# Segment sums of a graph kernel: a DVE scan over transposed rows in place of match matrices

## The chip, the cores and the metric

The kernel runs on one core of a Trainium2 chip. The metric is the time of one execution in microseconds of device time, median of several runs. Five engines work side by side: TensorE (PE), VectorE (DVE), ScalarE (ACT), GpSimd (POOL) and SyncE (SP), which here only issues transfers.

## The reference

A graph of 50,000 nodes (128 features) and 25,000 edges sorted by destination passes two residual layers, each followed by a layer norm. What matters here is the first layer's two rounds of messages and the second layer's sums of edge features:

```python
def scatter_mean(x_t, src, dst, n):
    agg = segment_sum(x_t[src], dst, n)
    deg = segment_sum(ones_like(dst), dst, n)
    return agg / clip(deg, 1.0)[:, None]

x_t = scatter_mean(x0 @ W1 + b1, src, dst, n)
x   = relu(layer_norm(x_t, g1, be1))
x_t = scatter_mean(x @ W2 + b2, src, dst, n)
x   = relu(layer_norm(x + x_t, g2, be2))
x0  = layernorm(x0 + (x @ Wo + bo + x0))
e_aggr = segment_sum(edge_attr, dst, n) / max(cnt, 1.0)
h = batch_norm(concat([x0, e_aggr, u[batch]]) @ V1 + c1)
out = layernorm(x0 + relu(h) @ V2 + c2)
```

## The kernel before

Only nodes with an incoming edge need the message rounds, so both are done by edge slot, in 49 groups of 512 slots (`GE`), each group 4 tiles (`TG`) of 128. A slot holds the sum over all edges of its destination up to and including its own, and the last slot of a destination holds the whole sum. There are five parts, each a block of its own with all engines meeting at its end.

**The prologue** loads and sorts out indices, and computes the degree of each slot. `first` becomes the position at which each slot's destination began: a running maximum by doubling steps (`running_max`, L367 to L375) along 98 rows of 256 slots, then, over two trips through PE, the same along the 98 row ends, and the difference of the positions. `deg` (L439) is that degree.

**Stage A** is the first message round. Each engine runs its own loop over the groups, in a fixed order written out by hand in its `body`, `NB` = 4 buffers deep. SP loads for group n+3 the row of 513 destinations, broadcast over all 128 partitions (`load_rows`, L464), and the source indices and degrees. POOL issues for group n+3 four indirect gathers of `x` rows (`gather`, L500), 128 rows each, which wait until the sums of group n-1 have read that buffer, and then multiplies the normed rows of group n-3 by g1 (`scale_z`, L640). DVE compares the destination row with each partition's own destination (S, a match matrix, L475) and with the last destination before the tile (Q, L476). PE's `sums` (L659) multiplies the gathered rows by S: that transposes them and sums them by destination within a tile. DVE's `carry` (L484) adds, tile after tile, the last column of the tile before where Q says that it is the same destination. PE's `look_up` (L671) searches the slots that belong to source nodes, `product` (L682, L683) multiplies by W1; DVE takes statistics (`stats`, L778), `moments`, `variance`, `rstd` (r, nmr), adds be1 to the rows of group n-3 (`shift_z`, L772, which needs POOL's multiply) and counts (`count`, L806); ACT compares, normalizes and applies the relu; SP stores. SP also writes 23 fills of 1904 KB for the table of stage B.

**Stage B** is the second round: POOL gathers x1 rows for group n+3 (L500) and then scatters finished rows of group n-3 with 4 indirect transfers (`scatter`, L512). Edge features are summed in the same way in a second PSUM tile (`eT`).

**Stage C** takes moments over all nodes, **stage D** computes the dense layers.

The order on DVE in stage A, which the change rewrites:

```python
def body(t):
    chain(*t, between=lambda j: staged(GROUPS, lambda *m: stats(*m, j), t, -1))
    staged(GROUPS, find_sums, t, -1)
    staged(GROUPS, moments, t, -1)
    staged(GROUPS, find_hits, t, -1)
    staged(GROUPS, variance, t, -1)
    staged(GROUPS, match_up, t, 2)
    staged(GROUPS, find_slots, t, -1)
    staged(GROUPS, rstd, t, -1)
    staged(GROUPS, shift_z, t, -3)
    staged(GROUPS, find_end, t, -1)
    count(*t)
```

## Time and profile before

| | |
|---|---|
| median of 3 runs | 1706.61 us (1704.63 to 1709.2) |
| profiled execution: its time | 1702.62 us |
| profiled execution: its span | 1700.8 us |
| mean granted TensorE clock | 0.88 of full |
| busy: PE, DVE, ACT, POOL | 85%, 81%, 65%, 46% |
| prologue, to the first gather | 0 to 35.6 us |
| stage A | 35.6 to 377 us, its last gather issued at 340.2 us |
| stage B | 377 to about 903 us, its last scatter issued at 900.3 us |
| stage C | about 903 to 1135.5 us |
| stage D | 1135.5 to 1700.8 us |

The profile describes one execution. A group of instructions has its busy time, the mean length of one, and the idle time of the engine just ahead of it with what ended it ("issue" is time in which the engine waited for nothing that the profile shows). In a timeline each row has its start, its length, the engine, the line and what is written from what. Busy shares are means over stages that have different limits.

### The profile page before, as it was taken

The page shows a single profiled execution, that of the slowest core. Times are in us where ns is not written, and L with a number is a line of the kernel's source. Part 1 is how long each engine was busy: PE and PEld are TensorE (multiplying, and loading weights), DVE is VectorE, ACT ScalarE, POOL GpSimd, SP SyncE. Part 2 cuts the span into 40 slices and gives each one's busy share as a digit, 9 for nine tenths or more (in the row PEclk, how much of TensorE's full clock was granted, in tenths as well). Part 3 has the DMA queues.
Part 4 walks back from the last instruction along what each step waited for, and adds up shares of the span by engine and source line. Part 5 has one row for each costly group of instructions (what it writes and reads, how often), then busy time and mean ns, then how long its engine had stood idle before and what let it go on. Part 6 is the DMA issues. An engine that isn't in the chain of part 4 may idle for free. (4 is left out here: it accounts for less than half of the span.)

```text
span 1700.8 us, 40638 instructions
## 1 busy us (share of the span) xinstructions
PE 1445.6 (85%) x9758; PEld 1311.8 (77%) x9758; DVE 1369.2 (81%) x5829; ACT 1109.3 (65%) x3112; POOL 780.4 (46%) x733
## 2 busy tenths in 40 slices
PE   0899998958988888888873888859999999999998
PEld 0777777747877777777762776749999999999998
DVE  5699999967866666666655999948999999999997
ACT  0477777753544444444444999937887888888887
POOL 2788888827777777777771000001222222222221
PEclk9967777758978878888876999979999999999999
DMA  3689999947655555555417999934544454454441
GB/s 81 226 304 300 305 321 303 302 131 162 147 132 130 131 128 128 127 128 126 121 63 268 351 346 348 352 111 156 179 174 173 177 178 173 176 181 182 176 174 59
DMA packets 184499, 328.59 MB, mean 193 GB/s; under 512 B 48080, under 2 KB 103489, under 8 KB 181487
## 3 DMA queue, kind: packets, MB, share of 16 engines
q1 hardware_dynamic: 150254, 258.25, 44.8%
q0 software_dynamic: 21952, 43.39, 11.1%
q10 hardware_dynamic: 12244, 26.41, 4.0%
q8 instruction: 18, 0.29, 0.1%
q14 instruction: 31, 0.25, 0.0%
HBM read 226.90 MB, written 106.07 MB: 196 GB/s over the span
## 5 line engine op out<-in xcount | busy, mean ns | idle before, releaser
L1496 POOL TENSOR_TENSOR hb_d<-F_d,c_bc 128x640 f32<-128x640 f32 (+1 forms) x79 | 121.5, 1538 | 663.1 <-DVE F_d L1610 663.1
L512 POOL DMA_INDIRECT y_e_by_node<-ye_b,pidx_b x196 | 206.0, 1051 | 63.3 <-issue 57.8
L500 POOL DMA_INDIRECT xg_a<-in_x,idx_a x196 | 196.8, 1004 | 70.6 <-issue 51.5
L500 POOL DMA_INDIRECT xg_b<-x_by_slot,idx_b x196 | 189.9, 969 | 71.9 <-issue 62.4
L1556 ACT ACTIVATE aH_d<-psH_d,bn_shift,bn_scale 128x320 f32<-128x320 f32 x314 | 182.5, 613 | 61.1 <-ACT o_d L1579 37.5
L1340 PE MATMUL psG<-H_c 128*128 128x225 f32 (+1 forms) x782 | 170.7, 365 | 58.7 <-ACT H_c L1311 58.5
L1340 PEld LDWEIGHTS psG<-H_c 128*128 128x128 f32 (+1 forms) x782 | 143.0, 190 | 86.3 <-ACT H_c L1311 56.7
L1538 PE MATMUL psO_d<-v,aH_d 128*128 128x128 f32 x1564 | 193.7, 279 | 1.1 <-ACT aH_d L1556 1.1
L1538 PEld LDWEIGHTS psO_d<-v,aH_d 128*128 128x128 f32 x1564 | 189.3, 191 | 1.6 <-issue 1.2
L1579 ACT ACTIVATE o_d<-v_d,nmr_d,r_d 128x128 f32<-128x128 f32 x391 | 159.3, 482 | 40.7 <-DVE nmr_d L1652 40.7
L1070 ACT ACTIVATE em_b<-psT_b,rdeg_last 128x96 f32<-128x96 f32 x196 | 69.3, 353 | 164.5 <-DMA y_e_by_node<-ye_b,pidx_b 151.8
L1311 ACT ACTIVATE H_c<-H_c,h_s,h_r 128x128 f32<-128x128 f32 x391 | 158.6, 481 | 0.0
L682 PE MATMUL psZ_a<-w,aT_a 128*128 128x128 f32 x392 | 123.1, 406 | 21.1 <-DVE aT_a L484 21.1
L982 PE MATMUL psA_b<-S_b,xg_b 128*128 128x128 f32 x392 | 97.2, 339 | 36.3 <-DMA xg_b<-x_by_slot,idx_b 27.2
L701 ACT ACTIVATE z_a<-psZ_a,nmr_a,r_a 128x128 f32<-128x128 f32 x196 | 73.7, 456 | 69.7 <-DVE nmr_a L799 62.4
L1610 DVE TENSOR_SCALAR F_d<-F_d,h_r,h_s 128x128 f32<-128x128 f32 x391 | 107.4, 342 | 11.5 <-DVE F_d L1605 11.1
L1521 PE MATMUL psH_d<-hT_hi_d,vx_hi 128*128 128x320 f32 x314 | 111.1, 354 | 3.2 <-DVE eT_lo_d L1623 2.9
L982 PEld LDWEIGHTS psA_b<-S_b,xg_b 128*128 128x128 f32 x392 | 79.6, 252 | 39.7 <-issue 38.4
L1014 PE MATMUL psT_b<-ye_b,em_b 128*96 128x96 f32 x392 | 53.8, 292 | 65.7 <-DVE e_gram L1170 65.5
L682 PEld LDWEIGHTS psZ_a<-w,aT_a 128*128 128x128 f32 x392 | 78.8, 250 | 37.6 <-DVE aT_a L484 18.4
L659 PE MATMUL psA_a<-S_a,xg_a 128*128 128x128 f32 x392 | 82.9, 377 | 20.7 <-DMA xg_a<-in_x,idx_a 14.7
L1014 PEld LDWEIGHTS psT_b<-ye_b,em_b 128*96 128x96 f32 x392 | 45.7, 197 | 70.7 <-ACT ye_b L1072 65.6
(221 smaller groups left out, 4391.3 us busy)
## 6 DMA issues: line engine op xcount, KB each, us to landing
y_e_by_node<-fill_ye SPq DMA_DIRECT2D x23, 1904.0 KB
F_c<-y_e_by_node SPq DMA_DIRECT2D x78, 560.0 KB, 4.6
F_d<-y_e_by_node SPq DMA_DIRECT2D x78, 560.0 KB, 3.9
xb_c<-in_x SPq DMA_DIRECT2D x78, 320.0 KB, 3.3
xb_d<-in_x SPq DMA_DIRECT2D x78, 320.0 KB, 2.9
out<-o_d ACTq DMA_DIRECT2D x78, 320.0 KB, 2.2
drow_a<-dst_sorted SPq DMA_DIRECT2D x49, 256.5 KB, 4.7
drow_b<-dst_sorted SPq DMA_DIRECT2D x49, 256.5 KB, 3.6
```

The lines of the kernel that those rows point to most:

```text
L500: pool.indirect_dma_start(rows[b][:, j, :], None, table, bass.IndirectOffsetOnAxis(ap=idx[b][:, j:j + 1], axis=0)).then_inc(gat[b], 16)
L512: pool.indirect_dma_start(table, bass.IndirectOffsetOnAxis(ap=idx[b][:, j:j + 1], axis=0), rows[b][:, j, :], None, bounds_check=top, oob_i ...
L682: pe.matmul(o, aT[b][:, j, :], w1[:, :], start=True, stop=False)
L982: pe.matmul(psA[b % 2][:, j * P:(j + 1) * P], xg[b][:, j, :], S[b][:, j, :], start=True, stop=True)
L1311: last = act.activation(h0, h0, ACT.Identity, bias=h0_s[0:pr, bass.ds(n * BR + j, 1)], scale=h0_r[0:pr, bass.ds(n * BR + j, 1)])
L1340: last = pe.matmul(psG[:, 0:FW], H0[b][0:pr, j, 0:D], H0[b][0:pr, j, :], start=first, stop=end)
L1496: pool.tensor_tensor(hb[b][0:pr, 0:rr, :], F[b][0:pr, 0:rr, 0:D], bc(c2_bc[0:pr, :], pr, rr), ALU.add).then_inc(hb_done, 1)
L1521: pe.matmul(psH[k][:, 0:w], vx_hi[:, half], hT_hi[b % 2][:, cols], start=True, stop=False)
L1538: last = pe.matmul(psO[0:pr, j * D:(j + 1) * D], aH[b % 2][:, k, j * P:j * P + pr], v2[:, k, :], start=(k == 0), stop=(k == 1))
L1556: act.activation(aH[b % 2][:, k, cols], psH[k][:, 0:w], ACT.Relu, bias=bn_shift[:, k:k + 1], scale=bn_scale[:, k:k + 1]).then_inc(a_done, 1)
L1579: last = act.activation(o[b][0:pr, j, :], v[b][0:pr, j, :], ACT.Identity, bias=nmr[b][0:pr, j:j + 1], scale=r[b][0:pr, j:j + 1])
L1610: last = dve.tensor_scalar(h0, h0, h0_r[0:pr, bass.ds(n * BR + j, 1)], h0_s[0:pr, bass.ds(n * BR + j, 1)], ALU.mult, ALU.add)
```

## The change

Two things are done in another way.

The sums. PE now only transposes the gathered rows (`pe.transpose` against the identity, one pass in place of a matmul by S), so that slots lie along the free axis, and one DVE `tensor_tensor_scan` of 512 elements per partition does state = same × state + value, where `same` is 1 if a slot has the destination of the slot before. It starts from the last column of the group before. `same` is one byte per slot, computed once in the prologue, stored to memory, and loaded per group with a broadcast of 512 bytes over the partitions. S, Q and the destination row are gone, and with them `match_up` and its semaphore.

The degrees. The doubling steps are replaced by scans that count: one along each row, one along the 98 row ends, one along each row with the count before it.

```diff
--- before.py
+++ after.py
@@ prologue, DVE
-                    step(dve.tensor_tensor(same[:, :], dst_t[:, :], prv_t[:, :], ALU.is_equal))
-                    step(dve.tensor_tensor(first[1][:, :], same[:, :], pos[:, :], ALU.mult))
-                    step(dve.tensor_tensor(first[0][:, :], pos[:, :], first[1][:, :], ALU.subtract))
-                    k = running_max(first, 2 * P)
...
+                    step(dve.tensor_tensor(again_p[:, :], dst_t[:, :], prv_t[:, :], ALU.is_equal))
+                    dve.tensor_copy(same_u[:, :], again_p[:, :]).then_inc(same_ok, 1)
+                    dve.wait_ge(ones_ok, 1)
+                    step(dve.tensor_tensor_scan(in_row[:, :], again_p[:, :], ones_t[:, :], 0.0, ALU.mult, ALU.add))
+                    dve.tensor_copy(ends[:, 1:2], in_row[:, 2 * P - 1:2 * P])
+                    step(dve.scalar_tensor_tensor(ends[:, 0:1], in_row[:, 2 * P - 1:2 * P], 2 * P - 0.5,
+                                                  again_p[:, 0:1], ALU.is_ge, ALU.mult))
                     dve.sem_inc(runs_ok, 1)
 
                     dve.wait_ge(runs_t, 1)
-                    dve.memset(firstT[0][:, 0:1], 0.0)
-                    step(dve.tensor_copy(firstT[0][:, 1:TQ], ps_t[0:1, P:P + TQ - 1]))
-                    k = running_max(firstT, TQ)
+                    dve.memset(before_T[:, 0:1], 0.0)
+                    step(dve.tensor_copy(whole_T[:, :], ps_t[0:1, P:P + TQ]))
+                    step(dve.tensor_tensor_scan(before_T[:, 1:TQ + 1], whole_T[:, :], ps_t[0:1, 2 * P:2 * P + TQ],
+                                                0.0, ALU.mult, ALU.add))
...
+                    dve.tensor_tensor_scan(deg[:, :], again_p[:, :], ones_t[:, :], before_c[:, :], ALU.mult, ALU.add
+                                           ).then_inc(deg_ok, 1)
@@ prologue, SP
+                    sp.wait_ge(same_ok, 1)
+                    sp.dma_start(same_s.rearrange("(q n) -> q n", n=2 * P), same_u[:, :]).then_inc(same_kept, 16)
@@ prologue, PE and DVE
-                    for k, t in enumerate((src_f, dst_f, put_f)):
+                    for k, t in enumerate((src_f, put_f)):
...
-                    for k, t in enumerate((src_idx, dst_col, put_idx)):
+                    for k, t in enumerate((src_idx, put_idx)):
@@ helpers
-            eng.dma_start(drow[b][:, :], dst_s[bass.ds(n * GE, GE + 1)].rearrange("(o n) -> o n", o=1)
-                          .to_broadcast([P, GE + 1])).then_inc(row_in[b], 16)
...
-            wait(dve, done, TG * n + j)
-            dve.scalar_tensor_tensor(sums[b][0:parts, j, :], Q[b][0:parts, j, :], prev,
-                                         psum[0:parts, j * P:(j + 1) * P], ALU.mult, ALU.add
...
+        def segment_sums(dve, sums, same, row_in, psum, done, parts, n, b, f):
+
+            dve.wait_ge(row_in[b], 16 * f)
+            wait(dve, done, n)
+            hold(dve)
+            dve.tensor_tensor_scan(sums[b][0:parts, :], same[b][0:parts, :], psum[0:parts, :],
+                                   sums[b - 1][0:parts, GE - 1:GE], ALU.mult, ALU.add).then_inc(done, 1)
@@ stage A, PE
-                        pe.wait_ge(match, n + 1)
                         pe.wait_ge(gat[b], 64 * f)
-                        wait(pe, aT_done, TG * (n - 1))
-                        for j in range(TG):
-                            last = pe.matmul(psA[b % 2][:, j * P:(j + 1) * P], xg[b][:, j, :], S[b][:, j, :],
-                                             start=True, stop=True)
+                        wait(pe, aT_done, n - 1)
+                        for j in range(TG):
+                            last = pe.transpose(psA[b % 2][:, j * P:(j + 1) * P], xg[b][:, j, :], ident[:, :])
@@ stage A, DVE
                     def body(t):
-                        chain(*t, between=lambda j: staged(GROUPS, lambda *m: stats(*m, j), t, -1))
+                        chain(*t)
+                        staged(GROUPS, stats, t, -1)
...
-                        staged(GROUPS, match_up, t, 2)
@@ stage B, PE
-                            pe.matmul(psA[b % 2][:, j * P:(j + 1) * P], xg[b][:, j, :], S[b][:, j, :],
-                                      start=True, stop=True)
-                            last = pe.matmul(psE[b % 2][0:DE, j * P:(j + 1) * P], eg[b][:, j, :], S[b][:, j, :],
-                                             start=True, stop=True)
+                            pe.transpose(psA[b % 2][:, j * P:(j + 1) * P], xg[b][:, j, :], ident[:, :])
+                            last = pe.transpose(psE[b % 2][0:DE, j * P:(j + 1) * P], eg[b][:, j, :], ident[:, :])
@@ stage B, DVE
-                        a = carry(dve, aT, Q, psA[b % 2], aT_done, P, n, b)
-                        e = carry(dve, eT, Q, psE[b % 2], eT_done, DE, n, b)
-                        for j in range(TG):
-                            a(j)
-                            e(j)
+                        segment_sums(dve, aT, same, row_in, psA[b % 2], aT_done, P, n, b, f)
+                        segment_sums(dve, eT, same, row_in, psE[b % 2], eT_done, DE, n, b, f)
```

What this does to the order on DVE in stage A, just behind the loop, where the rows stand without the loop's register work. Before (aT are the sums with carry, st the statistics, z the rows that POOL has multiplied, S and Q the match matrices of group n+2):

```order
L484 SCALAR_TENSOR_TENSOR aT_a<-Q_a,aT_a,psA_a 128x128
L778 BN_STATS st_a<-psZ_a 128x6
L816 SCALAR_TENSOR_TENSOR hit_a<-n_le_a,n_sg_a 128x4
L821 SCALAR_TENSOR_TENSOR slots_a<-n_le_a,psV_a 128x2 x2
L786 BN_AGGR mv_a<-st_a 128x2 x4
L828 TENSOR_SCALAR hit_a<-hit_a 128x4
L792 TENSOR_TENSOR var_a<-mv_a,de 128x4
L475 TENSOR_TENSOR S_a<-drow_a,dst_col 128x512
L476 TENSOR_TENSOR Q_a<-drow_a 128x512
L832 TENSOR_TENSOR slots_a<-slots_a,hit_a 128x4
L797 RECIPROCAL r_a<-var_a 128x4
L799 SCALAR_TENSOR_TENSOR nmr_a<-mv_a,r_a 128x4
```

The first two rows stand four times in turn there. Now (the scan is listed as a SCALAR_TENSOR_TENSOR of 512 columns):

```order
L470 SCALAR_TENSOR_TENSOR aT_a<-same_a,aT_a,psA_a 128x512
L749 BN_STATS st_a<-psZ_a 128x6 x4
L786 SCALAR_TENSOR_TENSOR hit_a<-n_le_a,n_sg_a 128x4
L791 SCALAR_TENSOR_TENSOR slots_a<-n_le_a,psV_a 128x2 x2
L756 BN_AGGR mv_a<-st_a 128x2 x4
L798 TENSOR_SCALAR hit_a<-hit_a 128x4
L762 TENSOR_TENSOR var_a<-mv_a,de 128x4
L802 TENSOR_TENSOR slots_a<-slots_a,hit_a 128x4
L767 RECIPROCAL r_a<-var_a 128x4
L769 SCALAR_TENSOR_TENSOR nmr_a<-mv_a,r_a 128x4
L743 TENSOR_TENSOR z_a<-z_a,be_bc 128x512
L807 TENSOR_SCALAR x_idx<-slots_a 128x4
```

The carry no longer alternates with the statistics of the group before: all of a group's sums are done ahead of them, and the two full-width comparisons have left.

DVE in stage B, ahead of its loop, before:

```order
L1149 TENSOR_TENSOR ye_b<-psY_b,bo_bc 128x4x128
L1154 RECIPROCAL r_b<-var_b 128x4
L1156 SCALAR_TENSOR_TENSOR nmr_b<-mv_b,r_b 128x4
L1170 TENSOR_TENSOR e_gram<-psT_b,e_gram 96x97
L475 TENSOR_TENSOR S_b<-drow_b,dst_col 128x512
L476 TENSOR_TENSOR Q_b<-drow_b 128x512
```

and now, with the sums that follow:

```order
L1103 TENSOR_TENSOR ye_b<-psY_b,bo_bc 128x4x128
L1108 RECIPROCAL r_b<-var_b 128x4
L1110 SCALAR_TENSOR_TENSOR nmr_b<-mv_b,r_b 128x4
L1123 TENSOR_TENSOR e_gram<-psT_b,e_gram 96x97
L44 UNCONDITIONAL_BRANCH
L44 ISA
L22 REGISTER_ALU
L467 ISA
L470 SCALAR_TENSOR_TENSOR aT_b<-same_b,aT_b,psA_b 128x512
L470 SCALAR_TENSOR_TENSOR eT_b<-same_b,eT_b,psE_b 96x512
```

Two comparisons and eight carries of a group have become two scans; POOL's order is unchanged in both stages.

## Rows read from the trace of the kernel before

**Rows 1.** Busy time by stage: stage A to its last gather, stage B.

```profile
core 0: us, PE busy (x) PEld busy (x) DVE busy (x) ACT busy (x) POOL busy (x), PEclk, DMA share, GB/s
...
35.50:343.00 307.50, 272.54 (x1655) 219.25 (x1655) 276.83 (x1438) 217.92 (x761) 253.05 (x240) 0.77 0.89 294
...
377.00:900.50 523.50, 424.00 (x2940) 380.95 (x2940) 343.40 (x1326) 228.95 (x784) 395.92 (x392) 0.82 0.51 127
```

**Rows 2.** Timeline of POOL in stage A, one group and the next.

```profile
251.12 1.28 POOL L640 TENSOR_TENSOR z_a<-z_a,g_bc 128x512 f32<-128x512 f32 x1
252.56 0.99 POOL L500 DMA_INDIRECT xg_a<-in_x,idx_a  x1 [0.16 <-issue]
...
257.43 1.27 POOL L640 TENSOR_TENSOR z_a<-z_a,g_bc 128x512 f32<-128x512 f32 x1
...
340.21 2.51 POOL L640 TENSOR_TENSOR z_a<-z_a,g_bc 128x512 f32<-128x512 f32 x2
```

**Rows 3.** POOL's indirect issues by line: min/median/max in ns.

```profile
L512 POOL DMA_INDIRECT y_e_by_node<-ye_b,pidx_b x196: 983/992/1518, 418.4 to 899.3; - x196
...
L500 POOL DMA_INDIRECT xg_a<-in_x,idx_a x196: 940/947/1457, 35.6 to 339.3; - x196
L500 POOL DMA_INDIRECT xg_b<-x_by_slot,idx_b x196: 938/947/2289, 378.1 to 859.2; - x196
```

**Rows 4.** POOL's groups in stage B: busy us, mean ns, idle before.

```profile
L512 POOL DMA_INDIRECT y_e_by_node<-ye_b,pidx_b x196 | 206.0, 1051 | 63.3 <-issue 57.8 <-ACT idx_b L492 4.9 <-DMA y_e_by_node<-ye_b,pidx_b 0.3
L500 POOL DMA_INDIRECT xg_b<-x_by_slot,idx_b x196 | 189.9, 969 | 71.9 <-issue 62.4 <-ACT idx_b L492 9.2 <-PE psE_b L984 0.3
```

**Rows 5.** Timeline in stage B: POOL's issues among DVE's operations, at two places.

```profile
440.62 0.69 DVE L476 TENSOR_TENSOR Q_b<-drow_b 128x512 f32<-128x512 int32 x1
440.78 1.41 POOL L512 DMA_INDIRECT y_e_by_node<-ye_b,pidx_b  x1 [0.30 <-issue]
...
442.26 0.34 DVE L484 SCALAR_TENSOR_TENSOR aT_b<-Q_b,aT_b,psA_b 128x128 f32<-128x128 f32 x1
442.49 0.99 POOL L512 DMA_INDIRECT y_e_by_node<-ye_b,pidx_b  x1 [0.30 <-issue]
...
848.96 0.94 POOL L500 DMA_INDIRECT xg_b<-x_by_slot,idx_b  x1 [0.30 <-issue]
...
849.05 0.69 DVE L475 TENSOR_TENSOR S_b<-drow_b,dst_col 128x512 f32<-128x512 int32 x1
```

**Rows 6.** Timeline in stage A and its tail: the step that adds be1, and its neighbours.

```profile
255.61 0.68 DVE L772 TENSOR_TENSOR z_a<-z_a,be_bc 128x512 f32<-128x512 f32 x1
...
352.59 0.34 DVE L484 SCALAR_TENSOR_TENSOR aT_a<-Q_a,aT_a,psA_a 128x128 f32<-128x128 f32 x1
...
357.75 0.35 DVE L484 SCALAR_TENSOR_TENSOR aT_a<-Q_a,aT_a,psA_a 128x128 f32<-128x128 f32 x1
...
367.88 1.31 POOL L640 TENSOR_TENSOR z_a<-z_a,g_bc 128x512 f32<-128x512 f32 x1 [3.39 <-ACT z_a L701]
...
369.23 0.69 DVE L772 TENSOR_TENSOR z_a<-z_a,be_bc 128x512 f32<-128x512 f32 x1 [1.16 <-POOL z_a L640]
```

**Rows 7.** Timeline of the prologue on DVE: ends of the degree chain, a reciprocal.

```profile
19.27 0.42 DVE L421 TENSOR_TENSOR same<-dst_t,prv_t 98x256 f32<-98x256 int32 x1
...
25.28 0.06 DVE L429 MEMSET firstT<- 1x1 f32 x1 [0.58 <-PE ps_t L347]
...
28.90 0.43 DVE L439 SCALAR_TENSOR_TENSOR deg<-first,pos 98x256 f32<-98x256 f32 x1
...
30.49 1.38 DVE L449 RECIPROCAL rdeg<-degc 128x196 f32<-128x196 f32 x1
```

**Rows 8.** Timeline of PE at its lower level: match products of stage A, transposes of stage B.

```profile
249.43 2.08 PE L659 MATMUL psA_a<-S_a,xg_a 128*128 128x128 f32 x8
...
256.74 2.08 PE L659 MATMUL psA_a<-S_a,xg_a 128*128 128x128 f32 x8
...
599.82 1.06 PE L1025 MATMUL psX_b<-ident,n_b 128*128 128x128 f32 x4
```

156 lines of the change are left out of this document (56 added, 100 removed).

## The prediction

> **What bounds the kernel now.** I read the stage table first. In stage A [rows 1] PE and DVE are busy for about 90% of 307.5 us, POOL for 253 us, and the DMA engines for 0.89 of it: four candidates. The timeline of POOL decides. Between two indirect issues it always has 0.30 us without a record, and behind its multiply 0.16 us [rows 2]. Written out, a group of stage A is 1.28 (multiply) + 0.16 + 0.99 + 3 × 0.95 + 3 × 0.30 + 0.02 = 6.20 us of POOL. The multiplies at 257.43 and 340.21 are 13 groups apart: 6.37 us for each. So POOL has no free time there, and the 0.17 us over the sum is in issues that took longer than the median of 0.947 us [rows 3]. Stage B is the same: 392 issues are busy for 395.9 us and have 135.2 us of idle time ahead of them [rows 4], of which 391 × 0.30 = 117.3 are the fixed gaps and about 9 lie before the first; 8.9 us are left. **POOL's instruction stream bounds stage A to 343 us and all of stage B.** DVE (343 of 523.5 us busy) and PE (424) have room in B.
>
> So what DVE and PE save counts only where POOL feels it. The place is this [rows 5]: Q starts at 440.62 and ends at 441.31; the scatter that POOL started at 440.78 takes 1.41 us, 0.42 over its median. It behaves as if it had to wait until Q was over: 441.31 − 440.78 − 0.14 = 0.39. Taken over all issues (end of a comparison, or of the addition L772, minus the issue's start, minus 0.14) the rule gives 7.4 us for the 42 issues of steady stage A that it touches, where they took 7.7 over the median, and 12.2 us for 44 in stage B, where they took 12.2. Two kinds of row limit it. The carry L484 runs across the start of the scatter at 442.49, which takes 0.99, the median: an operation with one input in SBUF and one in PSUM does not delay. And S, starting 0.09 us after the gather at 848.96, delays nothing (0.94): only an operation that is already running does. Here the Trainium skill speaks (SBUF — State Buffer, Who interferes with whom): two SBUF inputs on DVE contend with a GpSimd instruction that reads SBUF, whichever comes first holding the port for its whole instruction, and one SBUF input does not. The trace agrees on the inputs and on the holding by DVE; that POOL holds it for its whole instruction no row shows, since S started inside the gather and was not stretched (0.69).
>
> **The change, part by part.**
>
> *Prologue.* The degree chain goes from 19.27 to 29.33: 10.06 us [rows 7]. The new one: comparison 0.42, copy to bytes at most 0.43, scan of 256 about 0.6, two small steps 0.3, trip over PE 0.58, small copy and scan of 98 0.6, trip and copy 0.5, scan 0.6: 4.0 us. With the transposes and copies of the destination columns gone (some 0.5) the prologue is 6.5 us shorter (5.5 to 7.5). Its new store of 25 KB goes out on SP while DVE works on, and the store of the degrees leaves later than it. POOL's first gather moves with it: −6.5.
>
> *The scan.* No row shows one. Below it is not cheaper than one pass over 512 columns (L772, 0.69); above, the slowest DVE operation here, the reciprocal, takes 1.38 us for 196 columns, so 3.6 for 512. I take 1.1, about the four steps of 0.26 that it replaces in stage A and that do the same arithmetic. The Trainium skill (DVE: opcode table, instruction layouts, handler registers and perf-mode slots, Datapath and trigger behaviour) says that the built-in scan runs at half throughput, from which I estimate 1.07 us plus overhead; the sum would be the same by it.
>
> *Stage A, DVE.* A round without S and Q took 5.16 us in the tail (352.59 to 357.75) [rows 6]. With the scan for the carries it is about 5.2, against POOL's 6.2 or more. So DVE gets 1 us ahead per group until something holds it, and that is L772: the rows of group n−3 have to be multiplied by POOL first. Before, it came 4.49 us after the start of that multiply (251.12, 255.61) [rows 2, 6]. After, DVE will stand waiting for it, and start 0.04 us after its end, as it did when it had waited (367.88 + 1.31, then 369.23) [rows 6]. POOL's next gather starts 0.16 us after that same end. **So L772 is already running when the gather starts, in every group**, and by the rule the gather waits 0.69 + 0.04 − 0.16 − 0.14 = 0.43 us. S and Q no longer delay, but L772, which did not before, now does: 6.20 + 0.43 = 6.63 us per group against 6.37. Over the 42 groups from the first multiply to the 43rd: +11. Ends: −7 if L772 never delays (42 × −0.17), +13 if it starts right at the gather.
>
> *Stage A, PE and DMA.* The products by S are 8 passes in 2.08 us, transposes 4 in 1.06 [rows 8], at the lower of PE's two levels, 1.2 GHz (over the stage it was granted 0.77 of 2.4 GHz, a mix of both [rows 1]). Its round at this level was 7.3 us (249.43 to 256.74) and becomes 6.3, under POOL's 6.63. No gain, no loss. The destination row falls from 256.5 to 64 KB per group; nothing waited for it in the steady stage: 0.
>
> *Tail of A.* From the 43rd multiply to the first gather of B it is 37.9 us (340.21 to 378.1) [rows 2, 3]. DVE was 4.5 us behind POOL there and will be 1.3 behind: −3.2. The four rounds after that are DVE's and PE's, at 5.2 to 6.3 us; 5.2 to 6.0 before. I take −2.5 in all (0 to −5).
>
> *Stage B.* No two-input operation of any length is left on DVE. Issues at their medians: scatters 206.0 − 196 × 0.992 = 11.6 us less, gathers 189.9 − 196 × 0.947 = 4.3 less, together 15.9; S and Q account for 12.2 to 13.5 of it by the rule; I take −14. Of the 8.9 us of loose gaps two of about 1.8 us come early, at 404 and 411 us, where POOL waits for sums: −1.5. B: −15.5 (−12 to −20). The two scans (2.2 us) replace eight carries (2.1) and lie in DVE's free time. A PE that falls to its lower level is covered by the same free time as now. Stages C and D are not touched.
>
> Sum: −6.5 + 11 − 2.5 − 15.5 = **−13.5 us**. Against the profiled execution (1702.6, its span 1700.8) that gives 1689.1. The median of the runs is 4 us above the profiled one: 1706.6 − 13.5 = **1693**.
>
> **Rivals.**
> 1. *L772 does not delay the gathers in A*: PE or ACT hold DVE back more than I think, or its start falls behind the gather's by a tenth of a microsecond. For it: the window is only 0.16 us wide, and the waking time of 0.04 rests on one row. Then A gives −7 instead of +11: −31.5, **1675**. Chance 0.26.
> 2. *Slower: the scan itself holds POOL's port.* A scan of 1.1 us that POOL's issues meet at random catches 8 × 2.2 / 10.2 = 1.7 issues per group in B, each for half of (1.1 − 0.14): 0.8 us, 49 × 0.8 = +39; in A 0.67 of them, 0.3 us, +13. Total −13.5 + 52 = +39, **1745**; locked in a luckier position, from 1712 on. It decides from 0.14 us per group of A and B. Against it: L484 has the same operands in the same memories and delays nothing [rows 5]. 0.08.
> 3. *The scan is slow.* DVE's round in A is 4.1 us and the scan; the total is worse than before once that passes 6.37 + 24.5 / 42 = 6.95, so from 2.8 us on. At 3.6, A is 7.7 us per group, +56, and B becomes DVE's too: about **1790**. 0.05.
> 4. *POOL does not get faster in B*, because the long issues come from something else that only keeps step with S and Q. Then −6.5 + 11 − 2.5 − 1.5: **1707**, no change. 0.07.
>
> My own forecast has 0.54, its own range 1684 to 1701.
>
> **How the numbers follow.** About 0.3% (5 us) is what a measurement of this kernel can tell from no change. The forecast and rival 1 hold 0.80, and rival 1 wholly lies below 1701. Faster: 0.26 and nearly all of 0.54, 0.78. Same: rival 4 and the edge of the forecast, 0.10. Slower: 0.12. The range takes in rival 1 with its spread at the low end and reaches to rival 4 above: 1668 to 1706.
>
> **What would show it.** First gather at about 29 us. In stage A, L772 starting 0.04 us behind the end of POOL's multiply, the first gather after it at about 1.4 us and the others at 0.95, and groups 6.6 us apart; rival 1 shows 6.2. In stage B, issues at 0.99 and 0.95, groups at 10.2 us against 10.55. The scan near 1.1 us. I am wrong if an issue of POOL is long while only a scan runs, if DVE rather than POOL has no free time in A, or if POOL's issues in B keep a mean over 1.03 us.

## The result, and the profile after

The changed kernel took **1688.5 us** (median of four runs, 1684.4 to 1693.0). The kernel before took 1705.6 us beside it. The ratio is 0.990, 95% interval 0.9874 to 0.9926. The forecast was 1693, with a range of 1668 to 1706, and faster at 0.78. The profiled run of the changed kernel took 1693.0 us (its span is 1691.1), against 1702.6 (1700.8) before: 9.7 us less in the spans, where the sum of the prediction had 13.5. These two profiles make the change look small: the one of the changed kernel is of the slowest of its four runs, the one before of a run below all four of the kernel before (1703.0 to 1709.2).

The stages of the changed kernel, in the columns of [rows 1]:

```profile
core 0: us, PE busy (x) PEld busy (x) DVE busy (x) ACT busy (x) POOL busy (x), PEclk, DMA share, GB/s
29.40:337.00 307.60, 284.67 (x1467) 216.49 (x1467) 273.01 (x1201) 221.81 (x760) 253.49 (x238) 0.60 0.78 263
373.00:893.30 520.30, 406.78 (x2548) 357.79 (x2548) 298.05 (x931) 228.61 (x782) 383.21 (x392) 0.74 0.43 109
```

Stage A (29.4 to 337) keeps DVE busy for 273 us although S and Q are gone from it. Stage B has 45 us less DVE work. In both the granted clock of PE is lower than in [rows 1], 0.60 and 0.74 where 0.77 and 0.82 stood.

The lines of POOL and of the scan (minimum/median/maximum in ns), which answer to [rows 3]:

```profile
L496 POOL DMA_INDIRECT y_e_by_node<-ye_b,pidx_b x196: 982/992/1024, 418.0 to 892.2; - x196
...
L484 POOL DMA_INDIRECT xg_a<-in_x,idx_a x196: 940/945/1365, 29.4 to 336.1; - x196
L484 POOL DMA_INDIRECT xg_b<-x_by_slot,idx_b x196: 938/947/990, 373.6 to 848.2; - x196
...
L470 DVE TENSOR_TENSOR_SCAN aT_a<-same_a,aT_a,psA_a x49: 1264/1276/1280, 38.1 to 353.1; 128x512 f32<-128x512 uint8 x49
L470 DVE TENSOR_TENSOR_SCAN aT_b<-same_b,aT_b,psA_b x49: 1267/1280/1282, 384.3 to 858.6; 128x512 f32<-128x512 uint8 x49
L470 DVE TENSOR_TENSOR_SCAN eT_b<-same_b,eT_b,psE_b x49: 1248/1251/1253, 385.5 to 859.8; 96x512 f32<-96x512 uint8 x49
```

No issue of stage B is long any more: maxima of 1024 and 990 ns, where they were 1518 and 2289. In stage A there is still a maximum of 1365. A scan takes 1.28 us, not 1.1. The groups of POOL in stage B (busy, mean, idle before), which answer to [rows 4]:

```profile
L496 POOL DMA_INDIRECT y_e_by_node<-ye_b,pidx_b x196 | 195.7, 998 | 67.5 <-issue 63.9 <-ACT idx_b L476 3.4 <-DMA y_e_by_node<-ye_b,pidx_b 0.3
L484 POOL DMA_INDIRECT xg_b<-x_by_slot,idx_b x196 | 187.6, 957 | 77.7 <-issue 68.2 <-ACT idx_b L476 8.9 <-DVE ye_b L1103 0.6
```

They are busy for 10.3 and 2.3 us less, but idle for 10.0 us more (145.2 against 135.2). That is the first riddle. Where those 10 us lie is seen in the timeline of POOL, and beside it what PE does in the ramp of stage B:

```profile
390.81 0.45 PE L945 MATMUL psA_b<-ident,xg_b 128*128 128x128 f32 x1 [6.68 <-DMA xg_b<-x_by_slot,idx_b]
...
394.26 0.80 PE L956 MATMUL psZ_b<-w,aT_b 128*128 128x128 f32 x2
...
402.31 0.94 POOL L484 DMA_INDIRECT xg_b<-x_by_slot,idx_b  x1 [3.99 <-issue]
...
410.29 0.49 PE L956 MATMUL psZ_b<-w,aT_b 128*128 128x128 f32 x2
...
412.99 0.94 POOL L484 DMA_INDIRECT xg_b<-x_by_slot,idx_b  x1 [5.98 <-issue]
...
883.16 0.98 POOL L496 DMA_INDIRECT y_e_by_node<-ye_b,pidx_b  x1 [8.11 <-issue]
```

Three gaps (4.0, 6.0, 8.1 us) stand where the kernel before had 1.95, 2.24 and 3.9. Between the first two a pair of products by w goes from 0.80 to 0.49 us: until about 409 us PE runs at its lower level, 1.2 GHz.

The second riddle is stage A. Two groups of it, POOL and DVE together ([rows 2] and [rows 6] before):

```profile
252.37 1.58 DVE L786 SCALAR_TENSOR_TENSOR hit_a<-n_le_a,n_sg_a 128x4 f32<-128x4 f32 x1
...
252.65 1.27 POOL L621 TENSOR_TENSOR z_a<-z_a,g_bc 128x512 f32<-128x512 f32 x1
...
255.37 0.94 POOL L484 DMA_INDIRECT xg_a<-in_x,idx_a  x1 [0.30 <-issue]
255.40 0.70 DVE L743 TENSOR_TENSOR z_a<-z_a,be_bc 128x512 f32<-128x512 f32 x1
...
258.82 1.28 POOL L621 TENSOR_TENSOR z_a<-z_a,g_bc 128x512 f32<-128x512 f32 x1
...
259.15 0.99 DVE L786 SCALAR_TENSOR_TENSOR hit_a<-n_le_a,n_sg_a 128x4 f32<-128x4 f32 x1
...
260.26 0.98 POOL L484 DMA_INDIRECT xg_a<-in_x,idx_a  x1 [0.16 <-issue]
...
261.41 0.69 DVE L743 TENSOR_TENSOR z_a<-z_a,be_bc 128x512 f32<-128x512 f32 x1
...
261.56 1.35 POOL L484 DMA_INDIRECT xg_a<-in_x,idx_a  x1 [0.30 <-issue]
```

L743 is the addition of be1 (L772 before). L786, `hit`, is a small step of the search (it adds n_le and n_sg, four columns, both in SBUF); in the profiled execution before it took 0.163 us. Here it lasts until POOL's multiply is over: 252.37 + 1.58 = 253.95 against 252.65 + 1.27 = 253.92, and 259.15 + 0.99 = 260.14 against 258.82 + 1.28 = 260.10. By its record `hit` starts about 0.28 us ahead of the multiply in 31 of the 42 groups (252.37 against 252.65), more than its own length, and is held all the same; so the rows do not show which of the two came first. What stands behind it on DVE starts after that, so L743 comes 1.3 to 1.5 us behind the multiply's end, not 0.04. It then runs as the *second* gather starts: 261.41 + 0.69 − 261.56 − 0.14 = 0.40 us, the 1.35 us of the row. In one group of four it starts just behind that gather (255.40 against 255.37) and delays nothing. So three groups take 6.6 us and one 6.2; from the first multiply (64.39) to the 43rd (337.04) it is 6.49 us per group.

In the prologue the degree chain now goes from 18.97 to 23.17, 4.2 us ([rows 7]: 10.06):

```profile
18.97 0.42 DVE L418 TENSOR_TENSOR again_p<-dst_t,prv_t 98x256 f32<-98x256 int32 x1
...
19.63 0.68 DVE L421 TENSOR_TENSOR_SCAN in_row<-again_p,ones_t 98x256 f32<-98x256 f32 x1
...
22.42 0.75 DVE L436 TENSOR_TENSOR_SCAN deg<-again_p,before_c,ones_t 98x256 f32<-98x256 f32 x1
```

The ledger of the two profiled executions, against the forecast of each term:

| stretch | before | after | difference | forecast |
|---|---|---|---|---|
| start to first gather | 35.6 | 29.4 | −6.2 | −6.5 |
| first gather to first multiply | 36.2 | 35.0 | −1.2 | – |
| 42 groups of stage A | 268.4 | 272.7 | +4.2 | +11 |
| 43rd multiply to first gather of B | 37.9 | 36.6 | −1.3 | −2.5 |
| first gather to last scatter of B | 521.3 | 518.6 | −2.7 | −15.5 |
| last scatter to the end | 801.5 | 798.9 | −2.6 | 0 |

The last row lies between 799 and 803 us over all profiles of this study, whichever kernel it is, so its 2.6 us are not put down to the change.

### The profile page after: what moved, and what is told of

The parts are those of the page before. It is cut to its first block and busy times, and to the rows that moved or that the text cites. A ratio compares the mean times of both kernels' runs of the same rounds, so it can differ in the third digit from the quotient of the medians.

```text
span 1691.1 us, 38381 instructions
## 1 busy us (share of the span) xinstructions
PE 1441.1 (85%) x9169; PEld 1285.9 (76%) x9169; DVE 1314.9 (78%) x5162; ACT 1114.3 (66%) x3112; POOL 770.7 (46%) x733
## 3 DMA queue, kind: packets, MB, share of 16 engines
q0 software_dynamic: 21952, 43.39, 10.3%
## 5 line engine op out<-in xcount | busy, mean ns | idle before, releaser
L484 POOL DMA_INDIRECT xg_a<-in_x,idx_a x196 | 199.9, 1020 | 64.8 <-issue 43.3
L496 POOL DMA_INDIRECT y_e_by_node<-ye_b,pidx_b x196 | 195.7, 998 | 67.5 <-issue 63.9
L484 POOL DMA_INDIRECT xg_b<-x_by_slot,idx_b x196 | 187.6, 957 | 77.7 <-issue 68.2
L661 PE MATMUL psZ_a<-w,aT_a 128*128 128x128 f32 x392 | 148.0, 479 | 3.7 <-DVE aT_a L470 3.0
L975 PE MATMUL psT_b<-ye_b,em_b 128*96 128x96 f32 x392 | 59.4, 312 | 84.4 <-DVE e_gram L1123 84.1
L975 PEld LDWEIGHTS psT_b<-ye_b,em_b 128*96 128x96 f32 x392 | 50.6, 215 | 89.6 <-ACT ye_b L1033 86.2
L661 PEld LDWEIGHTS psZ_a<-w,aT_a 128*128 128x128 f32 x392 | 95.2, 301 | 25.8 <-DVE aT_a L470 6.5
L1023 ACT ACTIVATE x2T_b<-psX_b,be_col,g_col 128x512 f32<-128x512 f32 x49 | 38.1, 777 | 96.9 <-PE psX_b L986 96.9
L1459 PE MATMUL psT_d<-ident,F_d 128*128 128x128 f32 x391 | 91.5, 276 | 9.6 <-DVE F_d L1561 9.6
L1475 PE MATMUL psH_d<-eT_hi_d,ve_hi 96*128 96x320 f32 x314 | 97.7, 311 | 0.0
L1476 PE MATMUL psH_d<-eT_lo_d,ve_hi 96*128 96x320 f32 x314 | 97.7, 311 | 0.0
```

The costliest lines, as they stand in the source:

```text
L484: pool.indirect_dma_start(rows[b][:, j, :], None, table, bass.IndirectOffsetOnAxis(ap=idx[b][:, j:j + 1], axis=0)).then_inc(gat[b], 16)
L496: pool.indirect_dma_start(table, bass.IndirectOffsetOnAxis(ap=idx[b][:, j:j + 1], axis=0), rows[b][:, j, :], None, bounds_check=top, oob_i ...
L661: pe.matmul(o, aT[b][:, j * P:(j + 1) * P], w1[:, :], start=True, stop=False)
L1459: pe.transpose(psT[:, j * P:j * P + pr], F[b][0:pr, j, 0:D], ident[0:pr, 0:pr])
L1475: pe.matmul(psH[k][:, 0:w], ve_hi[:, half], eT_hi[b % 2][:, cols], start=False, stop=False)
L1476: pe.matmul(psH[k][:, 0:w], ve_hi[:, half], eT_lo[b % 2][:, cols], start=False, stop=False)
```

## The experiments

Each kernel ran beside the kernel before. The chips of these runs gave that kernel medians of 1708 to 1717 us and a wide spread, so times of kernels are compared by their ratios or within one chip, and stretches of a few us by the profiles. A version of stage A in which the addition reads be1 from PSUM was planned and has no time; that this same addition, with one input in SBUF, would delay no gather is not shown.

**The changed kernel once more**, no edit.

> The changed kernel, once more, as the base for the others. Its four runs so far lie at two levels, 1692.6 and 1684.5 us. Theory C (PE's level in stage B's ramp decides): a run at the lower time shows PE granted over 0.5 in the stretch from 384 to 405 us, and POOL's two early gaps in B (4.0 and 6.0 us in the profile of 1692.96) shorter by 4 us or more in sum. Rival: the two early gaps stay and the 8 us lie in stage A or in C and D. Median 1688 +- 4 either way.

Measured: 1691.5 us (1683.1 to 1695.7), ratio 0.985 (0.980 to 0.990). Its profile is of a run of 1695.7, and repeats the first: 6.49 us per group in A, early gaps of 3.86 and 5.44 us, a last one of 8.43, B 518.0 us. No profile of a run near 1684 came up, so which stage holds the two levels was not settled by it.

**The addition of be1 ahead of `hit`.**

```diff
                         staged(GROUPS, stats, t, -1)
+                        staged(GROUPS, shift_z, t, -3)
                         staged(GROUPS, find_sums, t, -1)
...
                         staged(GROUPS, rstd, t, -1)
-                        staged(GROUPS, shift_z, t, -3)
```

> Stage A only: the addition of be1 stands ahead of the small step (hit) that POOL's multiply holds up now, so it can start as soon as the multiply ends. That is the case that the prediction had: it starts 0.04 us after the multiply's end, the FIRST gather then takes 1.4 us (0.43 over), the others 0.95, groups of 6.63 us, so +6 us against the changed kernel, about 1694. Rival: DVE is too late for it (it reaches the addition over 0.2 us after the multiply's end or between two issues' starts) and the groups keep 6.5 or go to 6.2 us, 1676 to 1688.

Timeline of its stage A:

```profile
250.00 1.28 POOL L621 TENSOR_TENSOR z_a<-z_a,g_bc 128x512 f32<-128x512 f32 x1
...
251.32 0.69 DVE L743 TENSOR_TENSOR z_a<-z_a,be_bc 128x512 f32<-128x512 f32 x1 [1.16 <-POOL z_a L621]
251.44 1.42 POOL L484 DMA_INDIRECT xg_a<-in_x,idx_a  x1 [0.16 <-issue]
...
251.93 0.16 DVE L786 SCALAR_TENSOR_TENSOR hit_a<-n_le_a,n_sg_a 128x4 f32<-128x4 f32 x1
```

This is stage A as the prediction had it, to the last term: L743 starts 0.04 us behind the multiply's end, the first gather takes 0.43 us more than 0.99, 42 groups take 6.62 us each (forecast 6.63), 9.6 us more than the first profile of the kernel before, where the prediction had +11. `hit` no longer meets the multiply and takes 0.16 us. The time was 1695.2 us (1687.2 to 1699.4), 3.7 over the changed kernel on the same chip, with overlapping runs; the groups of A account for +5.4. One thing was not expected: in this profile PE rose to its upper level early in B, the early gaps were 2.7 and 1.35 us and the last one 2.6, and **B took 507.0 us, 14 less than before**. With the changed sums and nothing else in B, the forecast of B (−15.5) nearly came out where PE's level was high early (−14.3). This profile is of the quickest of the four runs, 1687.2; the others took 1694.8 to 1699.4.

**The addition of be1 later**, behind two of the four counting steps.

```diff
                         staged(GROUPS, rstd, t, -1)
+                        staged(GROUPS, find_end, t, -1)
+                        count(*t, range(2))
                         staged(GROUPS, shift_z, t, -3)
-                        staged(GROUPS, find_end, t, -1)
-                        count(*t)
+                        count(*t, range(2, TG))
```

> Stage A only: the addition of be1 moves behind the first two of the four counting steps, about 0.7 us later (about 3.2 us after the multiply's start instead of 2.58). It then starts after the second gather (2.73) and ends before the third could wait for it (3.97 + 0.14). Theory P: no issue of A is long, groups of 6.2 us instead of 6.49 (42 of them: -12), about 1677. Rival 1: DVE, which is busy for 279 of 307 us in A, becomes the bound and groups stay at 6.4 to 6.5. Rival 2: the long second gather isn't the addition's doing and stays at 1.36.

```profile
252.28 1.28 POOL L621 TENSOR_TENSOR z_a<-z_a,g_bc 128x512 f32<-128x512 f32 x1
...
252.63 0.96 DVE L787 SCALAR_TENSOR_TENSOR hit_a<-n_le_a,n_sg_a 128x4 f32<-128x4 f32 x1
...
253.72 0.98 POOL L484 DMA_INDIRECT xg_a<-in_x,idx_a  x1 [0.16 <-issue]
...
255.01 0.95 POOL L484 DMA_INDIRECT xg_a<-in_x,idx_a  x1 [0.30 <-issue]
...
255.68 0.69 DVE L743 TENSOR_TENSOR z_a<-z_a,be_bc 128x512 f32<-128x512 f32 x1
```

L743 now starts between two starts of gathers (255.01 and 256.26) and ends 0.11 us behind the second of them, less than the 0.14 of the rule. Groups take 6.23 us, so 42 of them 11.0 us less than in the changed kernel. One group in four still has an issue of 1.08, where none was expected to be long. `hit` is held here too, for 0.97 us. The time is **1677.9 us** (1675.0 to 1683.9), ratio 0.980 (0.978 to 0.983): faster than the kernel before. On this chip the two versions with only transposes added in B (below), whose stage A is that of the changed kernel, took 1685.6 to 1692.1 in all their runs, so it is faster than the changed kernel too. The change of a group's time follows from where one operation of 0.69 us starts; DVE does the same work in all three versions.

**Two operations with two SBUF inputs back in stage B.**

```diff
                         staged(GROUPS, add_moments, t, -2)
+                        for k in range(2):
+                            dve.tensor_tensor(junk[k][:, :, :], bc(g1_bc[:, :], P, TG), bc(be1_bc[:, :], P, TG),
+                                              ALU.is_equal)
```

> Stage B only: two more comparisons on DVE per group, of 512 columns with both inputs in SBUF, into tiles that nobody reads, where S and Q of the kernel before stood. Theory P (port): the scatters' and gathers' medians stay (0.99 and 0.95 us), but single issues grow by up to 0.5 us again; the mean of the scatters rises from 0.996 to 1.03 to 1.07, all issues of B cost 10 to 25 us more than in the changed kernel, and B gets longer by about as much less what its gaps give back, so about 1700 to 1710. Rival (the long issues of B came from the matrix products by S, the larger destination row or the carries): issues stay at 0.996 and 0.956, B at 518 us.

**A second scan in stage B**, the control.

```diff
+                        dve.wait_ge(row_in[b], 16 * f)
+                        dve.tensor_tensor_scan(junk[b][:, :], same[b][:, :], psA[b % 2][:, :], 0.0, ALU.mult,
+                                               ALU.add)
                         segment_sums(dve, aT, same, row_in, psA[b % 2], aT_done, P, n, b, f)
```

> Stage B only: the scan of 128x512 is run a second time in each group, from the same flags and the same PSUM, into a tile that nobody reads, ahead of the real one. This is the control to the two comparisons with both inputs in SBUF, which brought back issues of up to 2.26 us and +20 us of B. Theory P: a scan has one input in SBUF, so no issue gets long: scatters mean 0.996 to 1.00, gathers 0.956, groups unchanged at 10.3 us; only the ramp and the end get longer, by 1.3 us in some rounds, so B at 518 to 524 us. Rival 2 of the prediction (the scan holds POOL's port): scatters' mean over 1.03, some issues over 1.3 us, B over 530.

POOL's groups in stage B with the two comparisons:

```profile
L496 POOL DMA_INDIRECT y_e_by_node<-ye_b,pidx_b x196 | 214.0, 1092 | 66.4 <-issue 65.8 <-PE psE_b L947 0.3 <-DMA y_e_by_node<-ye_b,pidx_b 0.3
L484 POOL DMA_INDIRECT xg_b<-x_by_slot,idx_b x196 | 193.8, 989 | 73.6 <-issue 64.7 <-ACT idx_b L476 8.9
```

and with the second scan:

```profile
L496 POOL DMA_INDIRECT y_e_by_node<-ye_b,pidx_b x196 | 195.6, 998 | 68.2 <-issue 66.6 <-ACT idx_b L476 0.9 <-DMA y_e_by_node<-ye_b,pidx_b 0.3
L484 POOL DMA_INDIRECT xg_b<-x_by_slot,idx_b x196 | 187.5, 957 | 77.8 <-issue 68.6 <-ACT idx_b L476 9.2
```

Two operations of 0.69 us with two SBUF inputs cost POOL 24.5 us more in its issues than the 383.3 of the changed kernel, and B 20 us (538.0). One of 1.28 us, as long as the two together, with one SBUF input costs its issues nothing (998 and 957 ns, as without it) and B 1.2 us at most (519.2). The two also differ in the operation and in the type of the flags, so that it is the second SBUF input which counts rests as well on the carries L484 of [rows 5]. The times are 1709.4 us (ratio 0.998, 0.996 to 1.000) and 1693.6 (0.989, 0.985 to 0.993). The mean of the scatters with the comparisons, 1.09 us, is over the 1.03 to 1.07 expected: the longest took 2.26 us, so both comparisons in a row can hold one issue. That issue had started *ahead* of both:

```profile
609.29 2.26 POOL L496 DMA_INDIRECT y_e_by_node<-ye_b,pidx_b  x1 [0.30 <-issue]
609.37 1.28 DVE L1121 TENSOR_TENSOR junk_b<-g_bc,be_bc 128x512 f32<-128x512 f32 x2
```

Eleven issues of this profile start 0.04 to 0.25 us ahead of the first comparison and are held, by 13.2 us together, about half of the whole cost; 22 others start 0.09 to 0.29 us ahead of it and are not. The longest issue of the kernel before is of the same kind. It lasts until 0.81 us behind the end of Q, and both S and Q started after it:

```profile
393.48 2.29 POOL L500 DMA_INDIRECT xg_b<-x_by_slot,idx_b  x1 [0.30 <-issue]
393.67 0.68 DVE L475 TENSOR_TENSOR S_b<-drow_b,dst_col 128x512 f32<-128x512 int32 x1
394.28 0.68 DVE L476 TENSOR_TENSOR Q_b<-drow_b 128x512 f32<-128x512 int32 x1
```

So an operation need not be running when the issue starts, and what decides between these cases is open.

The slow rival of the prediction, a scan that holds POOL's port, is refuted.

**PE kept busy in the ramp of B, first try.** Sixteen transposes of the identity ahead of each of the first four sums.

```diff
                     def sums(n, b, f):
+                        if isinstance(n, int) and n < 4:
+                            for k in range(16):
+                                pe.transpose(psY[:, 0:P], ident[:, :], ident[:, :])
                         pe.wait_ge(more_in[b], 64 * f + (16 if is_last(n) else 0))
```

> Stage B's first four groups only: 16 more transposes of the identity, into a PSUM bank that nobody reads before it is overwritten, ahead of each of the first four waits for the gathered rows. Theory C: PE is at its upper level through the ramp, the two early gaps of POOL (4.0 and 6.0 us) shrink to about 2 each, so -6 us against a run of the changed kernel that had them, and runs are at the lower of its two levels, 1682 to 1685. Rival: the gaps come from the gathers' landing and the depth of the pipeline, they stay, and the time is 1688 or, by the work added, up to 5 us more.

Measured 1693.4 us, early gaps 3.9 and 5.4 us: a miss. In its trace the third set of transposes runs from 396.48 for 3.2 us, at the lower level, where PE had work waiting. It reached the upper level at about 400 us instead of 409, and spent what that gave on the added work. This version could not tell the theories apart.

**Second try**: 40 and 28 transposes in the two stretches in which PE waits for rows anyway. They write where the sums go, so PE's wait for the sums before moves ahead of them.

```diff
+                        wait(pe, aT_done, n - 1)
+                        wait(pe, eT_done, n - 1)
+                        for k in range((40, 28)[n] if isinstance(n, int) and n < 2 else 0):
+                            pe.transpose(psA[b % 2][:, 0:P], ident[:, :], ident[:, :])
                         pe.wait_ge(more_in[b], 64 * f + (16 if is_last(n) else 0))
                         pe.wait_ge(gat[b], 64 * f)
-                        wait(pe, aT_done, n - 1)
-                        wait(pe, eT_done, n - 1)
```

> Stage B's first two groups only: 40 and 28 transposes of the identity in the two stretches (372 to 381 and 384 to 390 us) in which PE only waits for gathered rows. The run before had them also where PE was already the last to arrive, and lost there what it won. Theory C (PE's level decides the ramp): PE is at its upper level from about 391 us on, POOL's two early gaps in B fall from 3.9 and 5.4 us to about 2.7 and 1.4, as in the one profile where PE rose at 399 us; B lasts 512 to 513 us against 518. Rival (the rows land when they land, the gaps stay): 9 us of gaps and B at 518.

Stretches of B's ramp in the changed kernel (columns as above, the granted clock is the number behind POOL's):

```profile
381.60:393.60 12.00, 4.73 (x20) 3.95 (x21) 3.12 (x3) 0.21 (x1) 8.99 (x10) 0.50 0.91 110
393.60:405.60 12.00, 12.00 (x54) 9.56 (x55) 9.65 (x32) 4.01 (x15) 6.45 (x7) 0.50 0.66 100
405.60:417.60 12.00, 12.00 (x84) 10.37 (x82) 7.19 (x24) 7.89 (x28) 4.80 (x6) 0.87 0.39 102
```

and with the transposes in the waits:

```profile
381.60:393.60 12.00, 5.88 (x47) 5.47 (x47) 2.73 (x3) 0.20 (x1) 8.95 (x11) 0.95 0.94 141
393.60:405.60 12.00, 12.00 (x75) 9.77 (x75) 9.95 (x32) 5.89 (x22) 6.69 (x8) 0.76 0.74 101
405.60:417.60 12.00, 12.00 (x99) 10.00 (x99) 10.94 (x31) 8.30 (x30) 7.86 (x9) 1.00 0.52 132
```

PE gets 75 instructions done in the middle stretch instead of 54, in the same 12 us. The early gaps are 3.5 and 2.0 us instead of 3.86 and 5.44, and B takes 511.6 us, 6.4 less. About half of that is at the other end, which the edit does not touch, where the last gap was 5.0 us and not 8.4. The level did not stay up as expected: from 392.5 to 399 us PE was granted 0.50 again, and the gaps stayed over the 2.7 and 1.4 expected. The time is 1689.6 us (1687.6 to 1692.1), ratio 0.986 (0.984 to 0.988).

**PE kept busy through B**: the same, and 24 such transposes in every group from the seventh on.

> The same, and 24 such transposes ahead of the wait for gathered rows in each group of B from the seventh on, where PE waits for POOL in any case. Theory C for the end of B: PE is still at its upper level from 850 to 885 us, where it was at the lower one in three profiles, and POOL's last gap falls from 8.4 us to 2.6 or less; B at 506 to 508 us. Rival: the last gap comes from the trip of a group over four engines, stays at 8 us; or the added work makes PE the bound of B, with groups over 10.3 us.

Measured 1688.5 us (1685.6 to 1689.9), ratio 0.985 (0.984 to 0.987). The last gap is 3.8 us (2.6 or less expected), with a granted clock of 0.82 around it, where the changed kernel had 8.1 and 0.55. The groups kept 10.3 us. In the ramp PE fell to its lower level at about 395 us all the same and stayed there until 409, with gaps of 1.1 and 7.4 us, so B took 512.7 us and not 506 to 508.

All profiles by PE's level in B. The rise is the time from B's first gather to the first pair of products by w that takes 0.5 us or less; the last clock is granted from 25 us ahead of the start of the last gap to 8 us behind it; times are in us:

| kernel | rise | early gaps | last clock | last gap | POOL's issues | B |
|---|---|---|---|---|---|---|
| before | 20 | 4.2 | 0.71 | 3.9 | 395.9 | 521.3 |
| before, again | 18 | 7.2 | 0.76 | 4.2 | 396.2 | 524.9 |
| degree chain | 22 | 5.8 | 0.71 | 3.5 | 394.0 | 520.6 |
| degree chain, again | 32 | 10.5 | 0.71 | 3.3 | 396.0 | 527.2 |
| changed | 36 | 10.0 | 0.55 | 8.1 | 383.3 | 518.6 |
| changed, again | 35 | 9.3 | 0.59 | 8.4 | 383.0 | 518.0 |
| second scan | 37 | 10.1 | 0.61 | 8.7 | 383.1 | 519.2 |
| two comparisons | 25 | 5.9 | 0.50 | 7.0 | 407.8 | 538.0 |
| sixteen transposes | 27 | 9.3 | 0.61 | 8.7 | 383.0 | 518.3 |
| transposes in waits | 25 | 5.5 | 0.75 | 5.0 | 383.9 | 511.6 |
| transposes through B | 17 | 8.5 | 0.82 | 3.8 | 383.1 | 512.7 |
| be1 first | 20 | 4.0 | 0.76 | 2.6 | 383.1 | 507.0 |
| be1 later | 27 | 7.1 | 0.76 | 2.6 | 383.8 | 510.8 |
| be1 later, transposes in waits | 24 | 4.3 | 0.71 | 5.9 | 383.1 | 510.6 |

Among the profiles with the new sums, a rise of 20 to 27 us goes with early gaps of 4.0 to 7.1 us and one of 35 to 37 with 9.3 to 10.1. Two stand apart: in "sixteen transposes" the added work lay in the way, and in "transposes through B" the level fell again after its first rise.

**Both that helped**: be1 later, and the transposes in the waits.

> Both changes that helped: the addition of be1 behind the first two counting steps (A in groups of 6.23 us, 1677.9 alone), and PE kept busy in the two waits of B's ramp (40 and 28 transposes). In the profile of the first alone PE had risen to its upper level at 389 us by itself and B took 510.8 us, so the second has little left to win: 1674 to 1678, the same within its interval, with early gaps of 5 to 7 us in sum. Rival: the runs of the first alone were spread over 1675 to 1684 because PE rises early in some and late in others; then the second makes them all 1675 or lower, with a spread under 4 us.

Measured 1677.9 us (1673.7 to 1684.9), ratio 0.982 (0.979 to 0.985): no different from be1 later alone, with no smaller spread. The rival is refuted; the spread of some 10 us is not made by the ramp alone. Its profile is of the quickest run (1673.7); the early gaps are 4.3 us together, the last one 5.9, B 510.6.

**The degree chain alone**, on the kernel before: its running maxima replaced by the scans, everything else as it was.

```diff
...
-                    step(dve.tensor_tensor(first[1][:, :], same[:, :], pos[:, :], ALU.mult))
-                    step(dve.tensor_tensor(first[0][:, :], pos[:, :], first[1][:, :], ALU.subtract))
-                    k = running_max(first, 2 * P)
...
+                    step(dve.tensor_tensor_scan(in_row[:, :], again_p[:, :], ones_t[:, :], 0.0, ALU.mult, ALU.add))
...
-                    dve.scalar_tensor_tensor(deg[:, :], first[1][:, :], 1.0, pos[:, :], ALU.add, ALU.add
...
+                    dve.tensor_tensor_scan(deg[:, :], again_p[:, :], ones_t[:, :], before_c[:, :], ALU.mult, ALU.add
```

> The kernel before with the new degree chain alone (scans for running maxima; the destination columns, S, Q and the carries stay as they were). Theory: the first gather comes at 29.9 us against 35.58 (the copies of the destination columns, 0.3 to 0.5 us, are still there), stages A and B stay as before (43rd multiply 304.6 us after the first gather), so -6 us. Rival: a part of the 6 us comes from the missing destination columns, or the later stages eat it, then the first gather is at 31 or more, or A and B get longer.

The first gather came at 29.77 us, 5.8 earlier, as expected. The time was 1709.5 us, ratio 0.999 (0.996 to 1.002): here the gain did not arrive. Stage A ran in groups of 6.72 us, DVE 10.4 us behind the multiply and so beside the multiplies of the *next* groups, and `hit` was held in nearly each of them (its row, DVE, 100 to 300 us):

```profile
L806 DVE SCALAR_TENSOR_TENSOR hit_a<-n_le_a,n_sg_a 128x4 f32<-128x4 f32 x29 | 17.9, 617 | 0.1
```

**The kernel before once more**, for a profile of one of its longer runs, and **the degree chain once more.**

> The kernel before once more, for its profile: its runs spread over 1702 to 1728 us, those of the changed kernel over 1683 to 1696. With the degree chain alone, stage A ran in another pattern: DVE 10.4 us behind POOL's multiply instead of 4.56, the small step hit held up by that multiply in every group (0.617 us instead of 0.163), groups of 6.72 us instead of 6.39. Theory: the kernel before has the same two patterns, and which one a run falls into makes its spread; a profile of 1710 us or more shows hit at 0.4 to 0.6 us and groups of 6.5 us or more, one of 1703 shows 0.163 and 6.39. Rival: its spread is made in stages C and D, and stage A is always at 6.39.

> The kernel before with the new degree chain alone, once more, for a second profile. Theory: with the gathers started 6 us earlier the old sums fall into the slower pattern in some runs and not in others; a run of 1701 or less shows groups of 6.39 us, a run of 1708 or more 6.6 to 6.7. Rival: it is always at 6.72 with this prologue, and its runs spread for another cause.

The kernel before took 1716.9 us in these eight runs (1705.5 to 1728.4), while the same kernel beside them took 1708.5: ratio 1.003 (0.998 to 1.008). So two medians of one kernel can lie 8 us apart, more than the 5 us that the prediction allowed for. The profiled run took 1713.2 us. `hit` there:

```profile
L816 DVE SCALAR_TENSOR_TENSOR hit_a<-n_le_a,n_sg_a 128x4 f32<-128x4 f32 x31 | 12.1, 392 | 0.2
```

Its groups of A took 6.52 us on average, with L772 3.75 us behind the multiply's start and the third gather after it at 1.25 us; towards the end of A, at the 38th multiply, it went over by itself to the pattern of the first profile (4.56 us behind, 6.38 us). The second profile of the degree chain alone (a run of 1706.3) showed the same pattern, 6.54 us per group, not the 6.72 of the first. Its median was 1703.9 us, ratio 0.996 (0.991 to 1.001), which is what 6 us less would give, but its interval includes 1. The run lies between the two levels at which the two patterns were expected, so that expectation is not settled. So **the sums of the kernel before have at least three patterns in stage A**: 6.39, 6.52 and (with the new degree chain) 6.72 us per group, 14 us between the ends over 42 groups. The changed sums had 6.48 to 6.50 in every one of the seven profiles that left its stage A alone, with `hit` at 1.44 us in each.

## Why the prediction came out as it did

*What bounds the kernel.* POOL's stream of instructions bounds A and B: right. The differences in both stages are longer issues or gaps of POOL.

*The rule for a late issue* (end of an operation with two SBUF inputs minus the issue's start minus 0.14): its size is right, shown by three placements of the same addition (6.62, 6.49 and 6.23 us per group), and by two comparisons against one scan in B. Its condition, "only an operation that is already running does", is too narrow: eleven issues beside the added comparisons and the longest issue of the kernel before started first and were held all the same. This cost the forecast nothing, as the changed kernel has no pair of such operations in B. The prediction had a row only for DVE as the holder. `hit` ends 0.03 to 0.04 us behind POOL's multiply whenever they meet: the trace agrees that POOL can hold DVE too, until its instruction is over. On the order the records differ from the page: `hit` is the first by its record in 31 of 42 groups and waits all the same.

*Prologue*: right, −6.2 against −6.5.

*The scan*: 1.28 us against 1.1. It cost nothing, as DVE waited for POOL.

*Stage A* is the first step that failed (−7 against its term): "DVE will stand waiting for it, and start 0.04 us after its end". DVE was held there by the multiply, but at an earlier instruction than I looked at. `hit` has two SBUF inputs, though only four columns, and stands ahead of L743. So L743 came 1.3 to 1.5 us after the multiply's end, met the second gather in three groups of four and none in the fourth: +4.2 instead of +11. With `hit` moved behind, the numbers of that paragraph appeared (L743 0.04 us behind, 6.62 us per group). The mechanism was right; the list of instructions that it acts on was one short.

*Stage B's issues*: −12.6 against −14.

*Stage B's gaps* are the second step that failed: "A PE that falls to its lower level is covered by the same free time as now." The gaps grew by 10 us instead of shrinking by 1.5. In the ramp POOL waits for sums, and from 393.6 to 405.6 us PE is busy for all of the 12 us, at 0.50: there the length of its passes counts. In the changed kernel PE was at the lower level until 409 us. Where PE rose early, with the same sums, B took 507.0 us, and the 11.6 us between the two are in POOL's gaps (18.1 against 6.6 us). That PE's level makes the early gaps is likely, not shown: rise and gaps go together in the table, but with the transposes in the waits the gaps were 5.5, 8.5 and 4.3 us, and without them anything from 4.0 to 10.1, with no clear gain in the medians. For the last gap the evidence is weaker still: it fell to 3.8 us with transposes in every group, but to 2.6 in two profiles without any. Why the level stays down is open. The change halves PE's work ahead of those waits (the sums of a group were 16 passes and are 8 transposes), but the degree chain alone, with the old products, once rose late too (32 us, gaps of 10.5). The last gap was 3.3 to 4.2 us in all four profiles with the old sums, and with the new ones, leaving out the version with transposes in every group, 2.6 to 8.7: 8.1 to 8.7 in four, 2.6 to 7.0 in five.

*Tail of A*: −1.3 against −2.5, a term about twice too large.

*The sum*: the two misses, −7 in A and +13 in B, partly cancelled, and 3.8 us came from two stretches without a term. That the result lay within the forecast's own range is in part luck. By the medians the change gave 17 us, by the profiles 9.7. One reason is that the profile of before, against which the sum was made, was of a run below its median and of the quickest of the three patterns of A; the one longer run of that kernel with a profile was in another. The other is that the profile of the changed kernel was of its slowest run.

*Rivals.* The first (the addition delays nothing in A, 1675) is what be1 later made of it on purpose, at 1677.9. The second and third (the scan holds the port, or takes 2.8 us or more) are refuted by the second scan and by 1.28 us. The fourth (issues in B no faster) is refuted by 998 and 957 ns.

Open: in which stage the runs of 1684 and of 1693 us of the changed kernel differ. The two cases of B, 507 and 518 us, would be enough for it, but no profile of the unedited kernel at 1684 was had. Open too are what keeps PE's level down in B's ramp, and when an issue that starts ahead of an operation with two SBUF inputs is held.

## What to carry to other kernels

When two engines share a port, list every instruction that can hold it or be held, however few columns it has, and ask which comes first in each round: the step that is held sets where all the later ones fall. Once POOL's stream is the bound, moving one operation of DVE by 0.8 us was worth 11 us here, more than the whole change by its profiles (9.7). And a saving at the start or in a stage's steady part can be lost in the stages and ramps behind it: look at the granted clock of PE in the first and last groups, and at the pattern that two engines fall into, before adding terms up.

## What the runs showed of the hardware

- An operation of 128 x 4 on DVE, 0.16 us by itself, took up to 1.60 us beside one multiply of POOL, and ended 0.03 to 0.04 us behind it. It is held also where its record starts 0.28 us ahead of the multiply's.
- A scan (one-byte flags in SBUF, float sums in PSUM) of 128x512 takes 1.276 to 1.280 us (medians), of 96x512 1.251, and doesn't lengthen POOL's indirect issues (998 and 957 ns on average with one scan more).
- One indirect issue was held for 1.27 us over its median by two operations of 0.69 us back to back, the first of which started 0.08 us after it.
- With transposes of PE in otherwise idle stretches it was granted 0.95 from 381.6 to 393.6 us, where it was 0.50 without them. From 392.5 to 399 us, busy throughout, it was granted 0.50 even so.
- DVE and POOL fell into one of several patterns for nearly a whole stage (6.39, 6.52, 6.72 us per group), and changed over between two of them once, at the 38th of 49 groups.
